# Reordering the combine stage of a fused attention and mixture-of-experts block: projection one tile further ahead, other steps for choosing and placing, a fourth group of rows, last zero rows by two engines

**Profile.** The page is one execution under the profiler, slowest core; times in us unless marked ns, Lnnn a source line. Parts: engine busy times, 40 slices in busy tenths (PEclk is TensorE's granted clock), DMA queues, the critical chain, the costliest instruction groups (busy, mean ns, idle before and its releaser), DMA issues. The chain is left out here.

```text
span 2108.8 us, 42654 instructions
## 1 busy us (share of the span) xinstructions
PE 1930.0 (92%) x14231; PEld 843.9 (40%) x14231; DVE 1607.7 (76%) x2929; ACT 1481.7 (70%) x3088; POOL 1297.2 (62%) x1639
## 2 busy tenths in 40 slices
PE   5878999999999999999999999999999455599998
PEld 3431333333333333333333333333333344488887
DVE  3469899999999999999999999999960343574444
ACT  2211899989999899999899998999988211353433
POOL 3347777777777777777777777777760333443331
PEclk9975999999999999999999999999999656599999
DMA  4466576766677766777666677667752443531110
GB/s 113 148 183 179 152 198 190 202 190 181 191 188 211 190 182 192 197 194 200 189 181 191 187 204 198 181 193 193 202 168 75 132 126 106 166 119 43 37 39 16
DMA packets 315813, 338.69 MB, mean 161 GB/s; under 512 B 34303, under 2 KB 288720, under 8 KB 315473
## 3 DMA queue, kind: packets, MB, share of 16 engines
q1 hardware_dynamic: 304352, 312.78, 53.8%
q0 software_dynamic: 4688, 12.71, 2.0%
q10 hardware_dynamic: 6560, 10.49, 1.6%
HBM read 191.19 MB, written 137.22 MB: 156 GB/s over the span
## 5 line engine op out<-in xcount | busy, mean ns | idle before, releaser
L771 DVE TENSOR_REDUCE a_top<-a_m 128x1 f32<-128x512 f32 x2048 | 1273.2, 682 | 106.7 <-PE a_m L632 95.7
L756 ACT ACTIVATE a_p<-a_sc 128x512 f32<-128x512 f32 x2048 | 1109.1, 604 | 136.5 <-PE a_sc L653 55.6
L632 PE MATMUL a_m<-a_mk,a_mq 48*128 48x512 f16 x2048 | 724.8, 394 | 19.5 <-DVE a_top L771 18.0
L671 PE MATMUL a_o<-a_p,a_v 128*32 128x512 f32 x4096 | 546.3, 605 | 0.7 <-ACT a_p L756 0.7
L653 PE MATMUL a_sc<-a_ql,a_kk 51*128 51x512 f16 (+3 forms) x1280 | 414.2, 350 | 0.9 <-ACT a_p L756 0.5
L560 POOL TENSOR_SCALAR a_over<-a_diff 128x512 f32<-128x512 f32 (+2 forms) x384 | 365.8, 953 | 33.6
L653 PE MATMUL a_sc<-a_qr,a_kk 51*128 51x512 f16 (+3 forms) x1152 | 337.2, 346 | 0.2
L742 ACT ACTIVATE a_stage<-a_r 128x384 f32<-128x384 f32 x512 | 250.9, 490 | 72.8 <-PE a_r L625 66.3
L661 PE MATMUL a_sc<-a_ident,a_band 128*128 128x128 f32 x1472 | 274.1, 293 | 0.0
L632 PEld LDWEIGHTS a_m<-a_mk,a_mq 48*128 48x128 f16 x2048 | 191.3, 94 | 145.5 <-DVE a_top L771 88.8
L653 PEld LDWEIGHTS a_sc<-a_ql,a_kk 51*128 51x128 f16 x1280 | 116.6, 93 | 297.2 <-ACT a_p L756 233.7
(11 more groups left out here) (175 smaller groups left out, 2089.2 us busy)
## 6 DMA issues: line engine op xcount, KB each, us to landing
band_rows<-a_stage SPq DMA_DIRECT2D x128, 764.0 KB, 4.6
a_band<-band_rows SPq DMA_DIRECT2D x128, 512.0 KB, 4.5
a_band<-band_rows SPq DMA_DIRECT2D x128, 256.0 KB, 5.4
a_mq<-q_stack SPq DMA_DIRECT2D x64, 192.0 KB, 5.3
a_kk<-k_stack SPq DMA_DIRECT2D x64, 192.0 KB, 3.8
raw<-in_L_ffn_w ACTq DMA_DIRECT2D x10, 1024.0 KB, 5.5
a_v<-v_all SPq DMA_DIRECT2D x32, 256.0 KB, 4.5
a_mk<-k_stack SPq DMA_DIRECT2D x64, 96.0 KB, 5.4
```

The costliest lines, as they stand in the source:

```text
L632: pe.matmul(ring[(4 * T + x) % 3][:], mq[at, k, t * P:(t + 1) * P], mk[at, k, c0:c0 + 4 * P], start=True, stop=True).then_inc(to_take, 1)
L671: mm = pe.matmul(o[VC * g:VC * g + VC, :], v[:, k, j], pb[:, s % 2, 4 * P * g:4 * P * (g + 1)], start=j == 0, stop=True, skip_group_check= ...
L756: act.activation(pb[:, s % 2, 4 * P * bank:4 * P * (bank + 1)], sc[u % 3][:], ACT.Exp, scale=SOFT).then_inc(exps, 1)
L771: dve.tensor_reduce(top[:, k, t, quarter_:quarter_ + 1], ring[(4 * T + x) % 3][:], AX.X, ALU.max).then_inc(taken, 1)
```

**Old kernel.**

| what | value |
| --- | --- |
| median of 3 runs (lowest to highest) | 2110.93 us (2109.68 to 2113.71) |
| time of the profiled execution | 2111.42 us |
| its span in the profile | 2108.8 us |
| busy TensorE / VectorE / ScalarE / GpSimd over the span | 1930.0 / 1607.7 / 1481.7 / 1297.2 us |
| projections of the first two tiles of combine begin | 1651.48 us |
| first instruction of the experts stage | 1827.11 us |

**Computes.**

```python
x = L0_attn_q                                   # (2, 2048, 256)
a = layernorm(x)                                # then 16 heads of 16, scores with a relative table
ctx = softmax(Q @ K.T / sqrt(16) + Q . rel_table[clip(j - i + 128, 0, 256)]) @ V
x = x + ctx @ Wo + bo
h = layernorm(x)
probs = softmax(h @ wr + br)                    # 8 experts
top_p, top_i = top_k(probs, 2)
gate = top_p[:, 0] / (top_p[:, 0] + top_p[:, 1])
for e in range(8):                              # only the best expert of each row counts
    out += where(top_i[:, 0] == e, (gelu(h @ w1[e] + b1[e]) @ w2[e] + b2[e]) * gate, 0)
return x + out
```

**Patch.** TensorE keeps the projection of the next tile ahead: that of tile i + 1 is issued at step i, ahead of the logits of tile i - 2 and the turning of tile i - 1, and the logits now come ahead of the turning. VectorE chooses in odd steps and places in even ones, adds the logits' bias one step earlier, and splits the low half of weights in even steps, ScalarE the high half in odd ones. There are four row buffers instead of three. The eight pieces of zero rows at the end are issued by SyncE and ScalarE, four each.

```diff
--- before.py
+++ after.py
@@ -832,7 +832,7 @@
 EARLY = 4
-XR, GR = 4, 3
+XR, GR = 4, 4
 def load_first(sp, io, first, first_in, x, x_in):
@@ -889,8 +889,8 @@
         sent = [sem(f"c_sent{k}") for k in range(GR)]
         eps_done, xb_done, o_done, x1_done, stats_done, mv_done, sd_done, rs_done, xn_done, turned, xnt_done, lp_done, l_done = (
             sem(f"c_{n}") for n in ("eps", "xb", "o", "x1", "stats", "mv", "sd", "rs", "xn", "turned", "xnt", "lp", "l"))
-        step, oh_done, ranked, gap_done, named, slot_done, tail_done, filled, tables = (
-            sem(f"c_{n}") for n in ("step", "oh", "ranked", "gap", "named", "slot", "tail", "filled", "tables"))
+        step, oh_done, ranked, gap_done, named, slot_done, tail_done, filled, filled_too, tables = (
+            sem(f"c_{n}") for n in ("step", "oh", "ranked", "gap", "named", "slot", "tail", "filled", "filled_too", "tables"))
         x_h = io["L0_attn_q"].rearrange("b (t p) e -> p t b e", p=P)
         ct_h = hbm["ct"].rearrange("b (m p) s -> p b m s", p=P)
@@ -917,10 +917,10 @@
                     load(i)
                 sp.wait_ge(tail_done, 1)
-                for e in range(NE):
+                for e in range(0, NE, 2):
                     t = sp.value_load(tail[0:1, e:e + 1], min_val=e * ROOM, max_val=e * ROOM + N)
                     sp.dma_start(hbm["xs"][ds(t, P)], fill[:]).then_inc(filled, 16)
-                sp.wait_ge(filled, 16 * (NE + 1))
+                sp.wait_ge(filled, 16 * (NE // 2 + 1))
             @block.gpsimd
             def _(pool):
@@ -991,21 +991,29 @@
                 load(0, 1)
                 act.wait_ge(b1_turned, 1)
                 act.activation(b1[:], pb1[:], ACT.Copy).then_inc(b1_done, 1)
-                for i in range(ST + 1):
+                for i in range(ST + 2):
                     if i < ST:
                         act.wait_ge(mv_done, B * i + B)
                         sem_wait(act, rs_done, i - 1)
                         act.activation(sd[:, i % 2], mine(i)[:, :, RSTD], ACT.Sqrt, bias=eps[:]).then_inc(sd_done, 1)
-                    if i >= 1:
+                    if i >= 3 and i % 2 == 1:
+
+                        m = (i - 3) // 2 + 2
+                        load(m // 2, m % 2)
+                    if 1 <= i <= ST:
                         act.wait_ge(turned, i)
                         sem_wait(act, lp_done, i - 2)
                         act.activation(xnt[:, (i - 1) % 2], pn[(i - 1) % 2][:], ACT.Copy).then_inc(xnt_done, 1)
-                    if i < ST and i % 2 == 0:
+                    if i < ST and i % 2 == 1:
                         e, k = i // 4, i // 2 % 2
                         act.wait_ge(raw_in[k], 16 * e + 16)
                         act.activation((w1, w2)[k][0][:, e], raw[k][:], ACT.Copy, scale=WS).then_inc(hi_done, 1)
-                    if i >= 2 and i % 2 == 0:
-                        load(i // 4 + (i // 2 % 2), (i // 2 + 1) % 2)
+
+                act.wait_ge(tail_done, 1)
+                for e in range(1, NE, 2):
+                    t = act.value_load(tail[0:1, e:e + 1], min_val=e * ROOM, max_val=e * ROOM + N)
+                    act.dma_start(hbm["xs"][ds(t, P)], fill[:]).then_inc(filled_too, 16)
+                act.wait_ge(filled_too, 16 * (NE // 2))
                 act.wait_ge(b1_done, 1)
             @block.tensor
@@ -1028,33 +1036,43 @@
                         mm = pe.matmul(pr[:, 4], ones[:], ohb[:, q], start=q == 0, stop=q == 3, skip_group_check=True)
                     mm.then_inc(ranked, 1)
+                def project_out(i):
+                    k = i % 2
+                    pe.wait_ge(ct_in[k], 32 * (i // 2) + 32)
+                    sem_wait(pe, x1_done, i - 1)
+                    for b in range(B):
+                        for m in range(2):
+                            mm = pe.matmul(po[k][:, b], ct[:, k, b, m], wo[:, m], start=m == 0, stop=m == 1, skip_group_check=True)
+                    mm.then_inc(o_done, 1)
+
+                def score(i):
+                    k = i % 2
+                    pe.wait_ge(xnt_done, i + 1)
+                    sem_wait(pe, l_done, i - 1)
+                    for b in range(B):
+                        for m in range(2):
+                            mm = pe.matmul(pl[k][:, b], xnt[:, k, b, m], wr[:, m], start=m == 0, stop=m == 1, skip_group_check=True)
+                    mm.then_inc(lp_done, 1)
+
+                def turn(i):
+                    k = i % 2
+                    pe.wait_ge(xn_done, B * i + B)
+                    sem_wait(pe, xnt_done, i - 1)
+                    for b in range(B):
+                        for m in range(2):
+                            mm = pe.transpose(pn[k][:, b, m], xn[:, k, b, m * P:(m + 1) * P], ident[:])
+                    mm.then_inc(turned, 1)
+
+                project_out(0)
                 for i in range(ST + 2):
-                    if i < ST:
-                        k = i % 2
-                        pe.wait_ge(ct_in[k], 32 * (i // 2) + 32)
-                        sem_wait(pe, x1_done, i - 1)
-                        for b in range(B):
-                            for m in range(2):
-                                mm = pe.matmul(po[k][:, b], ct[:, k, b, m], wo[:, m], start=m == 0, stop=m == 1, skip_group_check=True)
-                        mm.then_inc(o_done, 1)
-                    if i >= 5 and i % 2 == 1:
-                        rank((i - 5) // 2)
+                    if i + 1 < ST:
+                        project_out(i + 1)
+                    if i >= 4 and i % 2 == 0:
+                        rank((i - 4) // 2)
+                    if i >= 2:
+                        score(i - 2)
                     if 1 <= i <= ST:
-                        k = (i - 1) % 2
-                        pe.wait_ge(xn_done, B * i)
-                        sem_wait(pe, xnt_done, i - 2)
-                        for b in range(B):
-                            for m in range(2):
-                                mm = pe.transpose(pn[k][:, b, m], xn[:, k, b, m * P:(m + 1) * P], ident[:])
-                        mm.then_inc(turned, 1)
-                    if i >= 2:
-                        k = (i - 2) % 2
-                        pe.wait_ge(xnt_done, i - 1)
-                        sem_wait(pe, l_done, i - 3)
-                        for b in range(B):
-                            for m in range(2):
-                                mm = pe.matmul(pl[k][:, b], xnt[:, k, b, m], wr[:, m], start=m == 0, stop=m == 1, skip_group_check=True)
-                        mm.then_inc(lp_done, 1)
+                        turn(i - 1)
                 rank(GROUPS - 1)
             @block.vector
@@ -1134,18 +1152,16 @@
                         attended(i)
                     if 1 <= i <= ST:
                         normal(i - 1)
-                    if i >= 3:
-                        scored(i - 3)
+                    if i >= 2:
+                        scored(i - 2)
+                    if i >= 3 and i % 2 == 1:
+                        if i == 3:
+                            dve.wait_ge(consts, 5)
+                        choose((i - 3) // 2)
+                    if i >= 2 and i % 2 == 0:
+                        low(i - 2)
                     if i >= 4 and i % 2 == 0:
-                        if i == 4:
-                            dve.wait_ge(consts, 5)
-                        choose(i // 2 - 2)
-                    if i >= 5 and i % 2 == 1:
-                        place((i - 5) // 2)
-                    if i < ST and i % 2 == 1:
-                        low(i)
-                scored(ST - 1)
-                choose(GROUPS - 1)
+                        place((i - 4) // 2)
                 place(GROUPS - 1)
```

**Predicted.** With VectorE's two waits gone, TensorE at the low clock or VectorE's own work bounds a pair. Savings of 46 us in the steady part, about 5 in the drain and 2 from zero rows sum to 53: 2110.9 to 2058 us, range 2044 to 2072.

**Effect.** The edit saved 2.8% of the run time.

| | before | after |
| --- | --- | --- |
| median (lowest to highest), 4 runs each | 2111.86 us (2109.68 to 2113.71) | 2051.98 us (2048.67 to 2055.31) |
| ratio, 95% interval | | 0.9721 [0.97, 0.9743] |
| span of the profiled execution | 2108.8 us | 2053.6 us |

The kernel is 59.9 us faster by the medians. The profiled execution of after is the slowest of its four runs, so the two traces show 55.2 us of it.

The account below looks back on a forecast made before the run.

Parts of the forecast that it names:

- the two waits of VectorE bound the stage: In combine, VectorE waits 80.4 us ahead of the addition of x: 43.7 for the projection, 36.8 for the scatter.
- the wait for the projection leave by issuing it one tile ahead: In combine's tile chain the next addition comes 8.91 us later; projection ahead takes its wait, 43.7 us, off the path.
- every second addition waits 7.28 us more for the scatter: In combine, every second addition of x waits 7.28 us more for the scatter that frees a row buffer.
- the 22.4 us for a pair: In combine before the change, a pair of tiles takes about 22.4 us by the trace.
- A pair was to take 13.5 us: In combine after the change, a pair takes 13.5 us, as denser work may lift TensorE's clock part of the time.
- TensorE's 14.0 at the low clock: In combine, TensorE bounds a pair at 14.0 us: twice 3.76 + 1.72 + 1.12, plus about 0.75 of counting.
- VectorE's 11.5: In combine, where TensorE's clock is full, VectorE bounds a pair with some 11.5 us of its own work.
- 81 had been forecast: From the addition of tile 2 to that of tile 14, 126.7 us fall to 81, 46 saved.
- The drain after tile 14: At the end of combine, after the addition of tile 14, the drain shortens by about 5 us.
- the two engines for the zero rows: At the end of combine, splitting the last zero rows gives about 2 us, as the last scatter then ends the stage.
- The experts were to be as before: In the experts stage, behind combine, no change of time was claimed.
- Transfers as the limit: In combine, a pair's 2.6 MB at only 114 GB/s saves nothing: about 2116 us; no separate chance given.

**Why the prediction came out as it did.**

The prediction was 2058 us, 2044 to 2072; measured were 2051.98 us, 59.9 less than before, where 53 less had been forecast.

The main cause is that both waits ahead of VectorE's addition of x left the path together, the one for the scatter that frees a row buffer and the one for the projection. They fell from 80.4 us over the stage to 10.4, and a pair of tiles from 22.0 to 12.0 us between the additions of tile 6 and tile 14. The runs show how it divides:

- TensorE's new order, the projection one tile ahead and the logits ahead of the turning, is the larger part. In the kernel before with four row buffers, which took 0.9894 of the time before, it led to 0.9695, about 42 us less; with three buffers it led to 0.9834, about 35 us less. In both cases the steps for choosing and placing were the old ones, and the zero rows by two engines came with it, which are worth under 1 us by the traces (below). Issuing the projection ahead is only some 8 or 9 us of this: with the projection back at its own step and the logits still ahead of the turning, the changed kernel took 2061.4 us, and a pair 13.5 us. The rest was not run alone. By the trace of that kernel it is that the logits no longer stand between the turning and the next projection: the time from one addition to the next, 8.91 us before, was 6.75 there, with a turning of 0.69 us instead of 1.12.
- The fourth row buffer is the other part. Put alone into the kernel before it gave 22.5 us, and the wait for the projection rose from 43.7 to 57.8 us, since it had stood behind the other. With three buffers and everything else of the change the kernel took 2077.4 us, about 25 us more, and before five of the additions VectorE waited 4.6 to 6.7 us for a scatter. Once TensorE's order is new, with the old steps for choosing and placing, the buffer was worth about 30 us. The two parts are worth more together than one by one (65 us against 22.5 and 35), as each alone leaves the other wait standing.
- The new steps for choosing and placing are no part of the gain. With the old ones and all else of the change the kernel took 2045.4 us, a ratio of 0.9695 where the changed kernel has 0.9721; the intervals overlap, so that the new steps cost something is likely and not certain. In the changed kernel VectorE waits about 1 us a pair for logits that the old steps took one tile later. Placing earlier was also no substitute for the buffer: with three buffers the new steps send a weight load into the scatter, which then lands in 6.3 us instead of 2.7.

Point by point:

- That the two waits of VectorE bound the stage, and that both leave the path with the projection ahead and the added buffer, was right. The prediction had the wait for the projection leave by issuing it one tile ahead; undone alone, that is worth only 8 or 9 of the some 40 us of TensorE's part, and by the trace the rest is the logits, no longer between the turning and the projection. It also said that every second addition waits 7.28 us more for the scatter. That wait stands in place of the one for the projection, 4.39 us, and the period grew by 4.5 us (13.46 against 8.91); the 22.4 us for a pair are right even so.
- A pair was to take 13.5 us, between TensorE's 14.0 at the low clock and VectorE's 11.5. This term was mis-sized: from the addition of tile 2 to that of tile 14 six pairs took 70.3 us, 11.7 each, where 81 had been forecast: 56.4 us saved and not 46. The granted clock over this stretch rose from 0.62 to 0.77, between the two levels of 1.2 and 2.4 GHz, so TensorE needed less than its 14.0. It was busy 54.0 of 70.3 us against 61.1 for VectorE, which set the pace for the most part: added work on VectorE, 13.5 us in all, made the kernel some 6 to 9 us slower. The 11.5 us for VectorE's own work were in no row (before, it was busy 8.05 of 18 us, which is 10.0 us a pair); in the changed kernel it was busy 10.4 of the 12.0 us, and about 1 us of the rest was its wait for the logits.
- The drain after tile 14 was to shorten by 5 us and the two engines for the zero rows to give 2. Together they gave 2.7 us, nearly all of it ahead of the last place: from the last place to the experts are 12.28 us before and 12.07 after. The issue of the last scatter ends at 1821.8 us before and 1763.6 us after, and the experts begin 5.3 and 4.7 us behind it. Before, the last zero rows were issued until 1825.05 us, 3.2 us behind the scatter; after, until 1761.3 us, 2.3 us ahead of it. So after the change the last scatter ends the stage, as forecast, but the zero rows before had ended it only some 0.6 us later than the scatter would have, and splitting them gave about that and not 2 us. This is an estimate from the two traces; the zero rows by one engine were not run alone.
- The experts were to be as before. That step failed, by 3.6 us (281.7 to 285.3), of which one wait of TensorE explains 2.3. The third tile reaches GpSimd's normalization later against the first split of a weight on VectorE: before it began 0.60 us ahead of it and took 1.22 us, in the changed kernel it began with it and took 5.65, and TensorE then stood 2.31 us for this tile. Before, the long operation was there too, but it fell on the fourth tile, for which TensorE did not wait. The timeline of before, GpSimd's operation on the third tile, the same with that on the fourth (6.28 us for the two, so 5.06 for the fourth), and VectorE's:

```profile
1834.81 1.22 POOL L1237 TENSOR_SCALAR x_tiles<-e_row 128x256 f32<-128x256 f32 x1 [2.39 <-DMA e_row<-x_rows]
...
1834.81 6.28 POOL L1237 TENSOR_SCALAR x_tiles<-e_row 128x256 f32<-128x256 f32 x2 [2.39 <-DMA e_row<-x_rows]
...
1835.41 2.29 DVE L1344 SCALAR_TENSOR_TENSOR w1l<-raw,w1h 128x2048 f16<-128x2048 f32 x1 [1.37 <-ACT w1h L1308]
```

And of the changed kernel:

```profile
1776.65 5.65 POOL L1253 TENSOR_SCALAR x_tiles<-e_row 128x256 f32<-128x256 f32 x1 [2.99 <-DMA e_row<-x_rows]
1776.66 2.31 DVE L1360 SCALAR_TENSOR_TENSOR w1l<-raw,w1h 128x2048 f16<-128x2048 f32 x1 [1.37 <-ACT w1h L1324]
...
1782.36 0.44 PE L1280 MATMUL e_px<-e_ident,x_tiles 128*128 128x128 f32 x2 [2.31 <-POOL x_tiles L1253]
```

  All five variants of the changed kernel show the longer operation on the third tile (5.50 to 5.78 us), and their experts stage takes 284.8 to 287.2 us; the kernel before with a fourth buffer has it at 1.22 us and a stage of 281.3. Where the other 1.3 us of the 3.6 lie was not followed. Why the rows of this tile come some 0.6 us later relative to the start of the stage was not settled; a third of a microsecond of it is already there when their load is issued.
- Transfers as the limit, the way to no gain, did not come (its 2116 us are also 5 more than nothing saved, without a reason): 198 GB/s flowed over the steady stretch where before it were 119, though the weight loads took 7.6 us to land instead of 5.6.

Two errors of the sum were of opposite sign, 10 us too little for the steady part and some 8 us too much for the drain and the experts, so it is partly luck that the traced difference of 55.2 us came so close to the forecast of 53. The medians differ by 4.7 us more than the traces, mostly because the profiled execution of the changed kernel is 3.3 us above its median.

**What to carry to other kernels.**

Where two waits end at the same instruction, the profile books the idle time on the later one; removing it alone uncovers the other, so price each by the period that the other still allows (here a pair of tiles took 22.0 us with both, 18.3 with the projection's alone, 16.4 with the scatter's alone, 12.0 with neither), not by its idle time. When an order of steps is changed to free a buffer sooner, look at which transfers move with it, and try the added buffer without the new order: here the buffer and TensorE's order without the new steps, 2045.4 us, were at least as fast as the whole, 2052.0. After a stage is emptied of waits, check the one behind it, where two engines may meet at another moment than before.

**What the runs showed of the hardware.**

- A group's scatter is four transfers of 128 rows. In the kernels with three buffers such a transfer landed in a median of 2.7 us where the 1 MB weight load went out 5 us before the first of the four, and in 6.3 us where the load went out in the middle of them; the load itself took 5.0 and 8.1 us.
- GpSimd's operation of 128 x 256 floats took 1.22 us alone and 5.65 us where it began together with the first of two VectorE operations of 2.3 us behind each other that read two tiles of SBUF; one that began 0.6 us after the first of them, in the kernel before, took 5.06 us. The Trainium skill ("GPSIMD Engine Reference", section "Key points") says that GpSimd shares its ways to SBUF with VectorE and meets contention with operations that have two inputs there; the trace agrees, as the GpSimd operation ended 1.1 us after the second of the two did, and 1.2 us after it in the kernel before.
- TensorE's granted clock was 0.62 over the part of the stage from tile 2 to tile 14 before and 0.77 after, and 0.87 in the steady part of the kernel with the old steps and four buffers, where 1 is the level of 2.4 GHz and 0.5 that of 1.2. Emptying a stage of waits does not raise it each time: between the additions of tile 6 and tile 14 it was 0.62 in the kernel before and 0.57 with the fourth buffer added alone, although the waits for the scatter were gone. Which waits decide it was not shown.
